# Attention and a mixture of experts on eight cores: four score banks, keys through the ring, another end of the last pair

## The chip, the cores and the metric

The kernel runs as one program on the 8 cores of one Trainium2 chip. Each core has its own engines: TensorE (PE, matrix products; its weight loads are PEld), VectorE (DVE), ScalarE (ACT), GpSimd (POOL) and the queue of SyncE (SP), which issues transfers. The metric is the device time of the slowest core, in microseconds.

## The reference

The input is x, 2048 tokens of 128 features. The output is x plus attention plus a mixture of experts, both of the layer norm of x.

```
qkv = x @ w_qkv.T;  q, k, v: 16 heads of 64
fenc = fourier @ w_fproj.T + b_fproj
q = q * cos + rotate_half(q) * sin + fenc
k = k * cos + rotate_half(k) * sin + fenc
attn = softmax(q @ k.T * 64 ** -0.5)
out = (attn @ v) @ w_out.T + b_out
logits = x @ w_router.T;  gates = softmax(logits), top 2 of 8 experts, with a capacity
hidden = silu(x @ w_gate.T);  y = sum over e of combine[:, e] * (hidden @ w_down[e].T)
```

## The kernel before

Every core computes 256 of the 2048 queries against all keys; keys and values of all heads are computed on each core. The heads go in 8 pairs (`PAIRS`), one head of a pair in rows 0 to 63 of a tile, the other in rows 64 to 127. The 2048 keys of a pair are walked through in 8 turns of 2 blocks of 128 keys, so there are 64 turns (`ALL`). The values that TensorE multiplies in one pass are rounded, and a product is made of three passes (high x high, high x low, low x high).

Kinds of events, each with a pair or a turn in its name:
- `S t`: scores of turn t, 16 matmuls on 64-row tiles into `scores_at`; ScalarE takes the exponential of 128x1024 into `probs` (L918; 4 slots); an adder, GpSimd as a rule, adds the probabilities up in `sums` (L512). `O t`: values, 8 matmuls on 64-column tiles into `oT`.
- `kk p c`: the keys of chunk c (512 of them, 4 chunks a pair), three matmuls of the whole array into `k_bank` in PSUM. VectorE then makes the product with the swapped sine (L1165, to `k_sin`), the product with the cosine (L1166) and the fencing add of `fenc` (L1173). SP moves `k_sin` to `k_turn` with four transfers that exchange the rows. `kf p c`: VectorE adds `k_turn` (L1180), ScalarE rounds into `kh` (L978). `kl p c`: VectorE takes what rounding left (L1186).
- `mx p c i h`: products of queries and keys for the running maximum, two matmuls on 64-row tiles at a time, each reduced by VectorE (L1211). After the last of a pair VectorE makes `mwide` from `mlead` and `mparts` (L1222), and TensorE turns it (`mq`).
- `v`: the values' projection; `qp`, `qs`, `qh`, `ql`: queries; `den p`, `oc p`, `pj p`: the sums of probabilities, the copy of `oT`, the output projection. `fold` adds the two halves of `sums`.
- `hd`, `lt`, `rank`, `ct`, `ex`: the experts, near the end.

Of the 8 banks of PSUM, `scores_at` has two, `oT` one, `k_bank` two and `ring` three. Every other product goes through the ring; `READER` names the engine that empties a bank, and a fill waits for the reader of what the bank held before (`wait_place`). `make_plan` gives each event a turn; `own_order` then makes the order of each engine, and `MOVES` shifts single events in it. Each engine works through its own list strictly in order, with semaphores between them.

Of the kernel before, what the change touches and what calls it, by code (L numbers as in the profile page):

```python
# [51 lines left out]
READER = {"xt": "act", "rk": "dve", "hd": "dve", "qp": "dve", "fe": "act", "mx": "dve", "mq": "turn",  # L52
# [12 lines left out]

def in_ring(ev):

    return ev[0] in READER and ev[0] != "xt"

# [46 lines left out]
DEN_AT, PROJ_AT = TURNS + 2, TURNS + 3  # L116
# [7 lines left out]
def make_plan():  # L124
# [57 lines left out]
    order = [("O", ALL - 2), ("dn",), ("O", ALL - 1), ("den", PAIRS - 1), ("oc", PAIRS - 1)]  # L182
    cols[ALL].sort(key=order.index)
    plan = {n - len(START): [ev] for n, ev in enumerate(START)}
    for t in sorted({*rows, *cols, *full}):
# [6 lines left out]
        if t % TURNS == TURNS - 1 and t < ALL:  # L192

            order = ("mx", "S")
            rows[t].sort(key=lambda ev: order.index(ev[0]))
            full[t].sort(key=lambda ev: ev[0] != "v")
            at_v = sum(ev[0] == "v" for ev in full[t])
            if t < ALL - 1:
                full[t].insert(at_v, ("mq", t // TURNS + 1))
# [37 lines left out]
PLAN = make_plan()  # L237
EVENTS = [ev for t in sorted(PLAN) for ev in PLAN[t]]
assert len(set(EVENTS)) == len(EVENTS)


def values_last(events):

    out = []
    for ev in events:
        at = len(out)
        if ev[0] == "mq" and ev[1]:
            while out[at - 1][0] == "v":
                at -= 1
        out.insert(at, ev)  # L250
    return out
# [16 lines left out]
def of_act(ev):  # L268
    return (ev[0] in ("S", "xt", "xl", "wh", "wf", "lv", "ln", "gh", "vw", "hd", "gx", "kf", "kn", "fe", "qh", "mq", "mr", "v", "oc")
            or ev == ("rank", 0) or ev[0] == "pj" and ev[1] < PAIRS - 1)  # L270


def of_dve(ev):
    return (ev[0] in ("ln", "lv", "wf", "rk", "kk", "kl", "qr", "qp", "mx", "hd", "lt", "rank", "ct", "ex", "den")
            or ev[0] == "kf" and ev[1] > 0 or ev in (("xt", 0), ("xl", 0), ("fold", PAIRS - 1))
            or ev[0] == "S" and ev[1] in DVE_ADDS or ev[0] == "pj" and ev[1] == PAIRS - 1)


def of_pool(ev):
    return ev[0] in ("S", "wl", "pj", "f3", "qs", "ql", "vl", "gl") or ev[0] == "fold" and ev[1] < PAIRS - 1  # L280
# [3 lines left out]
    "pe": (('mx', 1, 7, (2, 1, 0), -1), ('ex', 0, 0, (0,), -4), ('O', 5, 5, (6,), -6), ('S', 7, 7, (0,), 1),  # L284
           ('kf', 0, 0, (1,), -1), ('v', 2, 5, (6,), 1), ('v', 1, 7, (6,), -1), ('qp', 4, 4, (), 1), ('v', 0, 0, (4,), -2),
           ('v', 3, 3, (6,), 1),),
    "act": (('kf', 1, 7, (1,), 1), ('kf', 6, 6, (1,), 1),),
    "dve": (('kk', 1, 1, (2,), -1),),
    "pool": (),
# [20 lines left out]
ACT_EVENTS = own_order("act", values_last(EVENTS), of_act)  # L310
# [4 lines left out]
def fills():  # L315

    out = []
    for ev in PE_EVENTS:
        if ev[0] in READER:
# [58 lines left out]
def block_kernel(nc, x_in, w_in, wv_in, wf_in, wo_in, bo_in, wg_in, wd_in, cos_in, sin_in, swapped_in, four_in,  # L378
                 ident_in, tri_in, earlier_in, out):
    with ExitStack() as ctx:  # L380
# [31 lines left out]
        fenc = sb("fenc", [P, N])  # L412

# [981 lines left out]
```

## Time and profile before

| | before |
|---|---|
| median of 3 runs | 272.62 us (271.44 to 273.69) |
| the profiled execution | 274.31 us |
| its span on the slowest core | 272.5 us (cores: 266.8 to 272.5) |
| TensorE busy | 254.8 us, 94% |
| VectorE busy | 217.2 us, 80% |
| GpSimd busy | 173.9 us, 64% |
| ScalarE busy | 138.1 us, 51% |

The profile is of one execution. A group of instructions has a line and a tile in its name, with its number, busy time, mean duration and the idle time ahead of it. Times of the timeline are from the start of the span. Durations of matmuls overlap, since they are pipelined: how long one holds the engine is the distance to the next one's start. `PEclk` 1.00 is the full granted clock.

### The profile page before, as it was taken

The page shows a single profiled execution, that of the slowest core. Times are in us where ns is not written, and L with a number is a line of the kernel's source. Part 1 is how long each engine was busy: PE and PEld are TensorE (multiplying, and loading weights), DVE is VectorE, ACT ScalarE, POOL GpSimd, SP SyncE. Part 2 cuts the span into 40 slices and gives each one's busy share as a digit, 9 for nine tenths or more (in the row PEclk, how much of TensorE's full clock was granted, in tenths as well). Part 3 has the DMA queues.
Part 4 walks back from the last instruction along what each step waited for, and adds up shares of the span by engine and source line. Part 5 has one row for each costly group of instructions (what it writes and reads, how often), then busy time and mean ns, then how long its engine had stood idle before and what let it go on. Part 6 is the DMA issues. An engine that isn't in the chain of part 4 may idle for free.

```text
span 272.5 us, 6281 instructions; the slowest of 8 cores (266.8 to 272.5 us)
## 1 busy us (share of the span) xinstructions
PE 254.8 (94%) x2362; PEld 189.8 (70%) x2362; DVE 217.2 (80%) x427; ACT 138.1 (51%) x252; POOL 173.9 (64%) x118
## 2 busy tenths in 40 slices
PE   8599889999999989999999899999999999999993
PEld 8485456677677667876787678767876776677563
DVE  2569886898888888798879887988798878577662
ACT  2248566555546455645555465456555555563230
POOL 0114505578778695889587969796989677833720
PEclk9869999999999999999999999999999999999999
DMA  5999204212220212132113111221121114100000
GB/s 102 238 285 312 97 1 94 53 31 47 53 60 22 62 50 48 22 78 49 44 27 72 49 39 41 60 58 41 39 55 43 41 43 140 55 0 2 1 2 20
DMA packets 11534, 17.54 MB, mean 64 GB/s; under 512 B 2822, under 2 KB 5224, under 8 KB 11248
## 3 DMA queue, kind: packets, MB, share of 16 engines
q1 hardware_dynamic: 11504, 17.14, 25.1%
q8 instruction: 19, 0.31, 0.5%
q14 instruction: 11, 0.09, 0.1%
HBM read 9.00 MB, written 0.13 MB: 34 GB/s over the span
## 4 chain that ended last, share of the span: by engine, by line
PE 53%; DVE 23%; DMA 9%; issue 6%; SPq 5%; ACT 3%; DVEq 0%
PE ring L604 17%; PE scores_at L604 16%; PE oT L604 14%; DVE mparts L1211 7%; PE k_bank L604 6%; DMA k_turn<-k_sin 6%; SPq L575 4%; DVE k_sin L1165 3%; DMA probs<-in_x 3%; DVE k_bank L1180 3%; DVE k_bank L1166 2%; DVE mwide L1222 2%; DVE k_bank L1173 2%; DVE kl L1186 1%; ACT probs L918 1%
## 5 line engine op out<-in xcount | busy, mean ns | idle before, releaser
L512 POOL TENSOR_TENSOR sums<-sums,probs 128x1024 f32<-128x1024 f32 x45 | 107.3, 2384 | 24.1 <-ACT probs L918 19.9
L1211 DVE TENSOR_REDUCE mparts<-ring 128x1 f32<-128x512 f32 x128 | 82.1, 683 | 14.9 <-PE ring L604 14.6
L918 ACT ACTIVATE probs<-scores_at 128x1024 f32<-128x1024 f32 x64 | 66.0, 1031 | 52.7 <-PE scores_at L604 45.2
L604 PE MATMUL oT<-probs,v 128*64 128x256 f32 x512 | 63.0, 386 | 0.0
L604 PEld LDWEIGHTS oT<-probs,v 128*64 128x64 f32 x512 | 33.6, 136 | 20.9 <-issue 6.6
L604 PE MATMUL scores_at<-qh,kh 64*128 64x256 f32 x256 | 41.1, 316 | 0.7 <-ACT probs L918 0.6
L604 PE MATMUL scores_at<-qh,kl 64*128 64x256 f32 x256 | 36.3, 279 | 0.0
L604 PE MATMUL scores_at<-ql,kh 64*128 64x256 f32 x256 | 36.3, 278 | 0.0
L604 PE MATMUL scores_at<-mq,share 64*128 64x256 f32 x256 | 36.2, 278 | 0.0
L604 PEld LDWEIGHTS scores_at<-qh,kh 64*128 64x128 f32 x256 | 24.2, 185 | 12.0 <-issue 8.8
L604 PE MATMUL ring<-kh,qh 64*128 64x512 f32 x128 | 29.4, 452 | 3.0 <-ACT kh L978 1.7
L978 ACT CAST kh<-k_bank 128x512 fp32r<-128x512 f32 x32 | 18.9, 591 | 20.3 <-DVE k_bank L1180 16.7
L512 POOL TENSOR_TENSOR sums<-probs 128x1024 f32<-128x1024 f32 x7 | 16.8, 2397 | 17.3 <-ACT probs L918 17.3
L604 PEld LDWEIGHTS scores_at<-ql,kh 64*128 64x128 f32 x256 | 24.4, 186 | 0.7
L604 PEld LDWEIGHTS scores_at<-mq,share 64*128 64x128 f32 x256 | 24.5, 186 | 0.0
L604 PEld LDWEIGHTS scores_at<-qh,kl 64*128 64x128 f32 x256 | 24.4, 186 | 0.0
L1165 DVE TENSOR_TENSOR k_sin<-k_bank,swapped 128x512 f32<-128x512 f32 x28 | 19.2, 684 | 5.4 <-PE k_bank L604 5.4
L1166 DVE TENSOR_TENSOR k_bank<-k_bank,cos 128x512 f32<-128x512 f32 x32 | 22.1, 691 | 1.5 <-PE k_bank L604 1.5
L1180 DVE TENSOR_TENSOR k_bank<-k_bank,k_turn 128x512 f32<-128x512 f32 x28 | 19.4, 692 | 4.4 <-DMA k_turn<-k_sin 4.3
L604 PEld LDWEIGHTS ring<-kh,qh 64*128 64x128 f32 x128 | 12.4, 184 | 13.1 <-DVE mparts L1211 7.5
L1173 DVE TENSOR_TENSOR k_bank<-k_bank,fenc 128x512 f32<-128x512 f32 x28 | 19.6, 700 | 1.2
L604 PE MATMUL ring<-wvh,xh 128*128 128x256 f32 (+1 forms) x64 | 19.4, 303 | 0.2
(133 smaller groups left out, 423.7 us busy)
## 6 DMA issues: line engine op xcount, KB each, us to landing
k_turn<-k_sin SPq DMA_DIRECT2D x112, 64.0 KB, 2.1
probs<-in_x SPq DMA_DIRECT2D x4, 256.0 KB, 8.7
cos<-in_cos SPq DMA_DIRECT2D x4, 256.0 KB, 10.2
sin<-in_sin SPq DMA_DIRECT2D x4, 256.0 KB, 10.3
swapped<-in_swapped SPq DMA_DIRECT2D x1, 1024.0 KB, 13.5
swapped<-in_wd SPq DMA_DIRECT2D x1, 1024.0 KB, 5.0
probs<-in_four SPq DMA_DIRECT2D x4, 196.0 KB
w_raw<-in_w SPq DMA_DIRECT2D x5, 128.0 KB, 2.4
```

The source lines that it names most:

```text
L512: eng.tensor_tensor(to, to if n > 1 else old, new, ALU.add).then_inc(summed, 1)
L575: sp.dma_start(k_turns[n % 2][to:to + DH // 2, :], k_sins[n % 2][DH * h + 1 - half:DH * (h + 1):2, :])\
L604: return pe.matmul(o, l, r, start=start, stop=stop, skip_group_check=True)
L918: act.activation(probs[:, t % SLOTS, :, :, :].rearrange("p a b c -> p (a b c)"), scores_at[:, :, :].rearrange("p a b -> p (a b)"), ACT.Exp ...
L978: act.copy(kh[p % 2][:, CHUNK * c:CHUNK * (c + 1)], k_banks[n % 2][:, :]).then_inc(k_high_done, 1)
L1165: dve.tensor_tensor(k_sins[n % 2][:, :], k, swapped[:, at], ALU.mult).then_inc(k_sined, 1)
L1166: dve.tensor_tensor(k, k, cos[:, at], ALU.mult).then_inc(k_roped, 1)
L1173: dve.tensor_tensor(k, k, fenc[:, at], ALU.add).then_inc(k_fenced, 1)
L1180: dve.tensor_tensor(k, k, k_turns[n % 2][:, :], ALU.add).then_inc(k_summed, 1)
L1186: dve.tensor_tensor(kl[p % 2][:, at], k_banks[n % 2][:, :], kh[p % 2][:, at].bitcast(F32), ALU.subtract).then_inc(k_rest_done, 1)
L1211: dve.tensor_reduce(mparts[:, OWN_BLOCKS * h + i_q, c:c + 1], to[:, :], AX.X, ALU.max).then_inc(emptied["dve"], 1)
L1222: dve.tensor_tensor(mwide[:, :, :, :], lead, rest, ALU.max).then_inc(mwide_ready, 1)
```

## The change

1. `scores_at` gets four banks, so that two turns alternate; the scores of turn t wait for the exponential of t-2 (`exp_done, t - 1`) and no more for that of t-1. The first keys (pair 0) use the second pair of these banks as `k_bank`.
2. Keys of the pairs 1 to 7 take a bank of the ring. VectorE reads it twice (sine and cosine products) and frees it; the cosine product goes to `k_sums`, three parts of the `sin` table in SBUF. The fencing add, the turned sum, the rounding and the rest work there.
3. `rows_of_two_turns` puts the scores and maxima of turn t+1 right behind those of t. `MOVES` has new entries for all engines, and `values_last` goes.
4. The end of the last pair: its sums of probabilities are made 64 rows wide by matmuls with `ones` as weights, ahead of the last `O`; VectorE takes the reciprocal, multiplies `oT` by it (`oc`), and the projection is one matmul of the whole array for each block, added to `acc`. The second half of the output leaves on ScalarE's queue.
5. Small ones: the blocks of x are turned with `is_transpose`; one product of the fourier weights goes to GpSimd.

```diff
+def rows_of_two_turns(plan):
+    out = {t: list(evs) for t, evs in plan.items()}
+    for t in range(2, 61, 2):
+        rows = [ev for ev in out[t + 1] if ev[0] in ("S", "mx")]
+        out[t + 1] = [ev for ev in out[t + 1] if ev not in rows]
+        at = max(n for n, e in enumerate(out[t]) if e[0] in ("S", "mx")) + 1
+        out[t][at:at] = [("S", t + 1)] + [ev for ev in rows if ev[0] == "mx"]
+    return out
...
+        k_sums = [sin[:, CHUNK * s:CHUNK * (s + 1)] for s in (1, 2, 3)]
...
-        scores_at = ctx.enter_context(nc.psum_tensor("scores_at", [P, 2, TURN * OWN], F32))
+        scores_at = ctx.enter_context(nc.psum_tensor("scores_at", [P, 2, 2, TURN * OWN], F32))
-        k_banks = [bank(f"k_bank{i}") for i in range(2)]
+        k_banks = [scores_at[:, 1, i, :] for i in range(2)]
...
-                if t:
-                    pe.wait_ge(exp_done, t)
+                if t == 1:
+                    wait_low(pe, CHUNKS - 1)
+                if t >= 2:
+                    pe.wait_ge(exp_done, t - 1)
...
+                    dve.tensor_tensor(k_sins[n % 2][:, :], to[:, :], swapped[:, at], ALU.mult).then_inc(k_sined, 1)
...
+                    dve.tensor_tensor(here, to[:, :], cos[:, at], ALU.mult).then_inc(emptied["dve"], 1)
...
+                    dve.tensor_tensor(here, here, fenc[:, at], ALU.add).then_inc(k_fenced, 1)
...
-                    k = k_banks[n % 2][:, :]
+                    k = k_sums[(n - CHUNKS) % 3][:, :]
...
                     dve.tensor_tensor(k, k, k_turns[n % 2][:, :], ALU.add).then_inc(k_summed, 1)
...
-                    dve.tensor_tensor(kl[p % 2][:, at], k_banks[n % 2][:, :], kh[p % 2][:, at].bitcast(F32), ALU.subtract).then_inc(k_rest_done, 1)
+                    dve.tensor_tensor(kl[p % 2][:, at], k_sums[(n - CHUNKS) % 3][:, :], kh[p % 2][:, at].bitcast(F32), ALU.subtract).then_inc(k_rest_done, 1)
...
+                        for j in range(TURN):
+                            for h in range(2):
+                                last = mm(to[ROWS[h], 0:OWN], ones[:, 0:DH], probs[:, (ALL - 1) % SLOTS, h, j, :], start=False, stop=(j == 1))
...
+                    if p == PAIRS - 1:
+                        for i in range(OWN_BLOCKS):
+                            pe.wait_ge(o_copied, p + 1 + i)
+                            mm(slot(("pj", p, i))[:, 0:D], o_raw[:, P * i:P * (i + 1)], wo[:, p, :]).then_inc(filled, 1)
...
+                        dve.reciprocal(q_turn[:, :], to[:, 0:OWN]).then_inc(emptied["dve"], 1)
...
+                        dve.tensor_tensor(o_raw[:, at], oT[:, at], q_turn[:, at], ALU.mult).then_inc(o_copied, 1)
...
+                    dve.tensor_tensor(result[:, at], to[:, 0:D], acc[:, at], ALU.add).then_inc(result_ready, 1)
```

TensorE in the middle of the kernel before, from the maxima of one turn over the values to the scores of the next (`ring<-kh,qh` are the maxima, `oT` the values, `scores_at` the scores):

```order
L604 MATMUL ring<-kh,qh 128x512 x2
L604 MATMUL oT<-probs,v 64x256 x8
L604 MATMUL scores_at<-qh,kh 128x256 x2
L604 MATMUL scores_at<-ql,kh 128x256 x2
L604 MATMUL scores_at<-qh,kl 128x256 x2
L604 MATMUL scores_at<-mq,share 128x256 x2
```

And the changed kernel at the same place (`ring<-xh,wh` and its two fellows of 512 columns are the keys, `ring<-wvh,xh` begins the new values):

```order
L615 MATMUL ring<-kh,qh 128x512 x2
L615 MATMUL oT<-probs,v 64x256 x8
L615 MATMUL ring<-xh,wh 128x512
L615 MATMUL ring<-xl,wh 128x512
L615 MATMUL ring<-xh,wl 128x512
L615 MATMUL ring<-wvh,xh 128x256
```

The scores that stood behind the values now stand ahead of them, and what follows the values are keys.

VectorE in the middle of the kernel before, one chunk of keys and the end of a pair's maxima:

```order
L1180 TENSOR_TENSOR k_bank<-k_bank,k_turn 128x512
L1165 TENSOR_TENSOR k_sin<-k_bank,swapped 128x512
L1166 TENSOR_TENSOR k_bank<-k_bank,cos 128x512
L1173 TENSOR_TENSOR k_bank<-k_bank,fenc 128x512
L1211 TENSOR_REDUCE mparts<-ring 128x1 x2
L1186 TENSOR_TENSOR kl<-k_bank,kh 128x512
L1211 TENSOR_REDUCE mparts<-ring 128x1 x2
L1222 TENSOR_TENSOR mwide<-mlead,mparts 128x256
```

The changed kernel there (`sin` is the table whose parts are `k_sums`; L1173 is now the turned sum, L1179 the rest):

```order
L1179 TENSOR_TENSOR kl<-sin,kh 128x512
L1173 TENSOR_TENSOR sin<-sin,k_turn 128x512
L1157 TENSOR_TENSOR k_sin<-ring,swapped 128x512
L1162 TENSOR_TENSOR sin<-ring,cos 128x512
L1166 TENSOR_TENSOR sin<-sin,fenc 128x512
L1204 TENSOR_REDUCE mparts<-ring 128x1 x4
L1215 TENSOR_TENSOR mwide<-mlead,mparts 128x256
```

The four maxima stand together, the rest stands right ahead of the turned sum of the next chunk, and three operations of a chunk read two tiles in SBUF.

The end of TensorE's order before and after:

```order
L604 MATMUL oT<-probs,v 64x256 x4
L604 MATMUL ring<-ones,sums 64x1 x8
L604 MATMUL oT<-probs,v 64x256 x4
L604 MATMUL ring<-ones,probs 64x1 x16
L604 MATMUL ring<-wo,o_raw 128x128 x4
```

```order
L615 MATMUL oT<-probs,v 64x256 x4
L615 MATMUL ring<-sums,ones 64x256 x2
L615 MATMUL ring<-probs,ones 64x256 x4
L615 MATMUL oT<-probs,v 64x256 x4
L615 MATMUL ring<-wo,o_raw 128x128 x2
```

The sums from `probs` stand ahead of the last values, and are four wide matmuls where there were sixteen narrow ones.

## Rows read from the trace of the kernel before

**Rows 1.** The page, part 1: busy us, share of the span, instructions.
```profile
PE 254.8 (94%) x2362; PEld 189.8 (70%) x2362; DVE 217.2 (80%) x427; ACT 138.1 (51%) x252; POOL 173.9 (64%) x118
```
**Rows 2.** Stretches: us, PE, PEld, DVE, ACT, POOL busy (instructions), clock, DMA share, GB/s.
```profile
74.50:188.00 113.50, 109.50 (x1111) 83.06 (x1108) 98.70 (x166) 59.53 (x98) 89.39 (x57) 1.00 0.21 49
188.00:218.00 30.00, 29.91 (x298) 22.65 (x297) 26.19 (x45) 17.17 (x41) 24.61 (x16) 1.00 0.18 40
```
**Rows 3.** Timeline of TensorE: start, duration; from whole-array to 64-row tiles.
```profile
90.83 0.28 PE L604 MATMUL ring<-wvl,xh 128*128 128x256 f32 x1
90.94 0.28 PE L604 MATMUL ring<-wvh,xl 128*128 128x256 f32 x1
91.15 0.38 PE L604 MATMUL scores_at<-qh,kh 64*128 64x256 f32 x2
91.37 0.28 PE L604 MATMUL scores_at<-ql,kh 64*128 64x256 f32 x2
```
**Rows 4.** Waits: us in total, times, longest.
```profile
PE ring L604 <- DVE mwide L1222: 4.0, 6, 1.3
```
**Rows 5.** Groups by line, whole span: busy us, mean ns, idle before.
```profile
L918 ACT ACTIVATE probs<-scores_at 128x1024 f32<-128x1024 f32 x64 | 66.0, 1031 | 52.7 <-PE scores_at L604 45.2 <-POOL sums L512 7.4
...
L1173 DVE TENSOR_TENSOR k_bank<-k_bank,fenc 128x512 f32<-128x512 f32 x28 | 19.6, 700 | 1.2
...
L518 DVE TENSOR_TENSOR sums<-sums 128x512 f32<-128x512 f32 x1 | 0.7, 692 | 0.0
```
**Rows 6.** Timeline of VectorE within a chunk of keys.
```profile
171.28 0.70 DVE L1173 TENSOR_TENSOR k_bank<-k_bank,fenc 128x512 f32<-128x512 f32 x1
171.88 1.28 DVE L1211 TENSOR_REDUCE mparts<-ring 128x1 f32<-128x512 f32 x2
173.08 0.68 DVE L1186 TENSOR_TENSOR kl<-k_bank,kh 128x512 fp32r<-128x512 f32 x1
```
**Rows 7.** One tile's operations, mwide: ns min/median/max, first and last start.
```profile
L1222 DVE TENSOR_TENSOR mwide<-mlead,mparts x8: 424/757/1587, 38.7 to 236.3; 128x256 fp32r<-128x256 f32 x8
```
**Rows 8.** Timeline of VectorE and GpSimd around one of them.
```profile
151.52 2.37 POOL L512 TENSOR_TENSOR sums<-sums,probs 128x1024 f32<-128x1024 f32 x1
...
152.59 1.59 DVE L1222 TENSOR_TENSOR mwide<-mlead,mparts 128x256 fp32r<-128x256 f32 x1
```
**Rows 9.** Timeline of both engines at 248 us.
```profile
248.18 1.55 DVE L512 TENSOR_TENSOR sums<-probs 128x1024 f32<-128x1024 f32 x1
248.72 1.59 POOL L1300 TENSOR_TENSOR acc<-acc,parts 128x256 f32<-128x256 f32 x1
```
**Rows 10.** One line's operations, L1186: ns min/median/max.
```profile
L1186 DVE TENSOR_TENSOR kl<-k_bank,kh x28: 678/681/692, 47.6 to 236.6; 128x512 fp32r<-128x512 f32 x28
```
**Rows 11.** Groups by line in the stretch 74.5 to 188.
```profile
L1300 POOL TENSOR_TENSOR acc<-acc,parts 128x256 f32<-128x256 f32 x8 | 5.9, 735 | 2.0 <-ACT parts L1023 1.6
L518 POOL TENSOR_TENSOR sums<-sums 128x512 f32<-128x512 f32 x4 | 5.1, 1272 | 0.0
L1222 DVE TENSOR_TENSOR mwide<-mlead,mparts 128x256 fp32r<-128x256 f32 x4 | 4.6, 1151 | 0.1
```
**Rows 12.** One line's operations, L512 on GpSimd: ns min/median/max, starts.
```profile
L512 POOL TENSOR_TENSOR sums<-sums,probs x45: 2349/2388/2409, 51.7 to 258.4; 128x1024 f32<-128x1024 f32 x45
L512 POOL TENSOR_TENSOR sums<-probs x7: 2386/2398/2405, 46.4 to 216.2; 128x1024 f32<-128x1024 f32 x7
```
**Rows 13.** Timeline of the tail.
```profile
264.39 1.08 PE L604 MATMUL oT<-probs,v 128*64 128x256 f32 x8
...
265.30 0.58 PE L604 MATMUL ring<-ones,sums 128*64 128x1 f32 x16
...
269.07 0.61 DVE L1259 SCALAR_TENSOR_TENSOR result<-ring,inverse,acc 128x128 f32<-128x128 f32 x2
```
**Rows 14.** Timeline of the start.
```profile
8.15 1.13 PE L604 MATMUL scores_at<-ident,probs 128*128 128x128 f32 x8 [0.19 <-DVE probs L1067]
...
12.12 0.68 DVE L1143 TENSOR_TENSOR xl<-scores_at,xh 128x512 fp32r<-128x512 f32 x1
```

More of the change, by code:

```diff
@@ L63, in reader, with is_read_by_event @@
     return "low" if ev == ("xt", 0) else READER[ev[0]]
+def is_read_by_event(ev):
+    return ev[0] in READER and not (ev[0] == "kk" and ev[1] == 0)
 def in_ring(ev):
-    return ev[0] in READER and ev[0] != "xt"
+    return is_read_by_event(ev) and ev[0] != "xt"
 def adder(t):
@@ L196, in make_plan @@
             full[t].sort(key=lambda ev: ev[0] != "v")
-            at_v = sum(ev[0] == "v" for ev in full[t])
+            full[t].sort(key=lambda ev: ev[0] != "kk")
             if t < ALL - 1:
-                full[t].insert(at_v, ("mq", t // TURNS + 1))
+                full[t].insert(sum(ev[0] == "kk" for ev in full[t]), ("mq", t // TURNS + 1))
         if t < TURNS:
@@ L234, in side_by_side @@
     return row + rest + [keys, values]
-PLAN = make_plan()
+def rows_of_two_turns(plan):
[6 more added lines that the diff above has]
+    return out
+PLAN = rows_of_two_turns(make_plan())
 EVENTS = [ev for t in sorted(PLAN) for ev in PLAN[t]]
 assert len(set(EVENTS)) == len(EVENTS)
[L242 to L251, printed above, removed]
 JOINT = {ev[1:3]: ("v", *ev[3:5]) for ev in EVENTS if ev[0] == "ka"}
@@ L595, in _ @@
                     load(wd[:, :, :], wd_in, down_here)
-            for i in range(OWN_BLOCKS):
-                sp.wait_ge(result_ready, i + 1)
-                load(out[:, i, :], result[:, D * i:D * (i + 1)], out_there)
+            sp.wait_ge(result_ready, 1)
+            load(out[:, 0, :], result[:, 0:D], out_there)
             sp.wait_ge(out_there, 16 * OWN_BLOCKS)
@@ L712, in folded_sums, with keys @@
                         last = halves(to[:, 2 * i_q + h:2 * i_q + h + 1], sums[:, p % 2, h, 0, P * i_q:P * (i_q + 1)], ones[:, 0:1],
-                                      start=(i_q == 0 and h == 0), stop=stop)
+                                      start=(i_q == 0 and h == 0))
                 return last
+            def keys(p, c, to):
+                w, at = slice(P * K, P * (K + 1)), slice(CHUNK * c, CHUNK * (c + 1))
+                return three(to[:, :], wh[p % 2][:, w], wl[p % 2][:, w], xh[:, at], xl[:, at])
             def fill(ev):
@@ L754, in fill @@
                     last = three(to[:, :], wh[p % 2][:, w], wl[p % 2][:, w], xh[:, at], xl[:, at])
+                elif kind == "kk":
+                    if ev[2] == 0:
+                        pe.wait_ge(wl_done, ev[1] + 1)
+                    last = keys(*ev[1:], to)
                 elif kind == "qp":
@@ L1033, in _ @@
                 handle(ev)
+            act.wait_ge(result_ready, OWN_BLOCKS)
+            act.dma_start(out[:, 1, :], result[:, D:2 * D]).then_inc(out_there, 16)
         @block.vector
```

177 lines of the change are left out of this document (69 added, 108 removed), and 12 rows, old and new, of the table MOVES.

## The prediction

> **What bounds the kernel now.** I began with the busy shares of the page: TensorE is busy for 94% of the span, VectorE for 80%, GpSimd for 64% [rows 1]. By stretches, the middle of the kernel is four head pairs in 113.5 us, 28.4 us each, with TensorE busy for 109.5 us of them, VectorE for 98.7 and GpSimd for 89.4 [rows 2]. So TensorE bounds a pair (27.4 us of 28.4), VectorE stands 3.7 us behind it (24.7), GpSimd 6 us (22.3). The change lightens TensorE; the question is what it does to the two behind it.
>
> **TensorE's order.** In two turns the old order is scores and maxima (64-row tiles), values (64-column tiles), maxima and scores (rows), keys and new values (whole array): four changes of the array's shape. The new one is scores, maxima, scores, maxima, then values, then keys: three. The timeline shows what a change costs: starts of like matmuls are 0.12 us apart (90.83 to 90.94), but from the last whole-array one to the first of 64 rows it is 0.21, and from that one to the next 0.22 [rows 3]. That is 0.09 + 0.10, say 0.2 us a change. Counted over both orders of events, 148 changes become 131: 17 x 0.2 = 3.4 us. TensorE's waits for `mwide` were 4.0 us in all [rows 4]; `mq` now stands behind `O` and keys, about 2.6 us after the last maxima instead of 1.7, so most of it could go. A second pair of score banks costs no operation.
>
> **VectorE's operands: the step that decides.** The old fencing add, turned sum and rest (L1173, L1180, L1186) read the key bank in PSUM and one SBUF tensor. The new ones read `k_sums`, which is a part of the `sin` table in SBUF, and `fenc`, `k_turns` or `kh`, also in SBUF. So 3 operations for each of 28 key chunks, 84 in all, change from one SBUF input to two. Their own length does not change: an add with two SBUF inputs of 128x512 took 0.692 us at the end, where GpSimd does nothing, the old fencing add 0.70 and the old rest 0.68 [rows 5, 6]. They start 0.60 us apart when nothing holds them [rows 6].
>
> But beside a working GpSimd such an operation waits. The kernel before has one: `mwide`, with both inputs in SBUF. Its eight times run from 0.424 to 1.587 us [rows 7]. At 152.59 it began while GpSimd's add of 151.52 (2.37 us, so until 153.89) was running, and it ended at 154.18, 0.29 us behind that add; its 256 columns had waited for the whole rest of it [rows 8]. The reverse is there too: an `acc` add of GpSimd, 0.735 us as a rule, began at 248.72 within VectorE's add of 248.18 to 249.73 and took 1.59 [rows 9]. The operations with one PSUM input show none of this: 0.678 to 0.692 us over all 28 rests [rows 10].
>
> The Trainium skill, "SBUF — State Buffer", section "Who interferes with whom", says that a VectorE instruction with two SBUF inputs contends with a GpSimd instruction that reads SBUF, and that the later one is blocked for the whole of the other. The trace agrees, both ways (1.587 and 1.59 us). By the rule alone, with the two kinds of work never at once, a pair is 29.2 us or more; by the mean wait of `mwide` in the rows it is 24.0 + 13 x 0.73 = 33.5.
>
> **How much it waits.** Per pair of heads 12 such operations and `mwide` now queue on VectorE, whose own work there is 24.7 less the 0.7 us that `mwide` waited on average in these stretches (mean 1.151 against 0.424 [rows 7, 11]): 24.0 us. I sized it in two ways.
> First by shares. Three quarters of GpSimd's time are its adds of 2.39 us [rows 12] (24 + 4 of them, 67 of 89.4 us), the rest shorter operations (the fold of 1.27 us, adds of 0.74 [rows 11]). Who arrives at random inside them finds half of one left, on average about 1.0 us. With a pair lasting L, GpSimd is at work for 22.3/L of it: L = 24.0 + 13 x 1.0 x 22.3/L, which gives L = 33.
> Second by a walk over one pair, in the new orders, with these durations (0.60 a slot of VectorE, 0.55 after a release, 2.39 an add, 1.03 an exponential [rows 5, 6, 12]). From one turned sum `kf` at 0: sine, cosine and fence products end at 2.4, four maxima at 4.8; the casts and both exponentials let GpSimd add from 3.3 to 5.7 and, behind the first rest, again from 6.25 to 8.5. The two rests `kl` stand together in this period: the first waits 0.9 us, the second 2.25, and the next `kf` begins at 9.05. The other three periods came to 9.7, 7.75 and 6.6 us, since `kl` and `kf` stand in a row there and GpSimd's second add gets between them. Sum 33.1 us, with 9.9 us of waiting over 13 operations.
> Behind a late `kf` waits the cast of `kh` on ScalarE, behind that in its queue the next exponential, and on TensorE the maxima; the ring's banks for key chunks wait for VectorE too. So VectorE's lateness is the pair's lateness, and TensorE's savings turn into idle time there.
> I take 33.0 a pair: +4.6 on 28.4, or +1.15 a chunk. The first two of 28 chunks are made before GpSimd's first add at 46.4 [rows 12]: 26 x 1.15 = +29.9. The stretch 188 to 218 already took 30.0 [rows 2], so 1.6 comes off: **+28.3 us**.
> Bounds: below, the two kinds of work could interleave without a gap, and GpSimd is the bound: 22.3 + 12 x 0.55 + 0.3 = 29.2 a pair, +0.8 x 6.5 = +5. Above, every operation waits 1.0 us, though GpSimd's share falls: 37 a pair, +56. I stay in the middle because the share rule and the walk agree and neither knows of a reason for lockstep.
>
> **The rest.** In the last stretch, without keys, three changes of shape fewer: -0.6. Tail: the sums of the last pair now stand ahead of `O 63`. From the scores' last product: `O 62` (0.91 us to the next matmul), six sums matmuls of 64 columns at 0.23 each (1.4), `O 63` (0.9), two products (0.3 each, from the pair L1259 that took 0.61), a projection (0.3), an add (0.3) and gaps of about 0.5: the second half is there at 264.39 + 4.7 = 269.1, where it was at 269.68, and it leaves on a second queue [rows 13]: -0.9 in all. The fp32 transposes at the start become true transposes; that can save up to 0.8 us each, but the rounding's rest waited in VectorE's queue until 12.12 behind the statistics, long after the transpose of 8.15 [rows 14]: I take 0, with 2 us as its bound. The fourier weights' product on GpSimd: 0.3 us off VectorE, hidden.
> Sum: 28.3 - 0.6 - 0.9 = +26.8. The profiled execution took 274.3 (272.5 of span, 1.8 around it): 301.1. It stands 1.7 above the median of 272.6; on the median it is 299.4, **300 us**.
>
> **Rivals.**
> *The waits overlap with idle time or the interleaving is near perfect* (GpSimd-bound): 272.6 + 5 - 1.5 = 276. For it: VectorE idles 3.7 us a pair. Against: `kl` and `kf` adjacent, so that an add gets between them. 0.14.
> *The other side, faster: the contention costs nothing that shows*, because the operations fall where GpSimd rests (6 us a pair), and TensorE stays the bound. Then 3.4 + about 3 of the 4.0 us + 0.9 come off: 272.6 - 7.3 = 265. It decides if VectorE's waits stay below its slack, 3.7 us a pair or 0.3 us an operation; `mwide` waited 0.7. 0.14.
> The Trainium skill, "TensorEngine Tiling (Array Packing)", section "Key Properties", says that changing the tiling mode drains the engine; by it fewer changes are a gain wherever TensorE is the bound. The trace agrees with 0.2 us a change, and by it alone the result is this rival's.
> *The ring is too narrow as well*: three banks now hold keys too, and TensorE waits for readers that themselves wait; a period adds half a microsecond on top: 28 x 0.5 = 14, 314 us and up. 0.06 above the range.
> The forecast itself, 285 to 320 us: 0.66.
>
> **How the numbers follow.** Likeliest 300, its own range 285 to 320. The range is 275 to 322: it takes in the GpSimd-bound case and leaves out the faster one (0.14) and a few in a hundred above. About 1% is what a measurement of this kernel can tell from no change. Faster by over 1%: 0.14. Within 1% (up to 275.3): 0.06, from the edge of the GpSimd-bound case. Slower by over 1%: 0.80.
>
> **What would show it.** The means of the fence add, turned sum and rest rise from 0.69 to about 1.4 us with minima at 0.69 and maxima near 3; VectorE busy near 95% in the middle; GpSimd's adds no longer within 2.35 to 2.41 but some up to 2.9; TensorE idle about 6 us a pair; pairs of 33 us. If these operations stay at 0.69 with GpSimd beside them, the main step is wrong and the time is near 265. If they are long and a pair still takes 29, the waits fell into idle time.

## The result, and the profile after

The changed kernel takes 332.2 us (median of 4 runs, 331.1 to 333.0) against 272.4 for the kernel before: 1.216 times [1.211, 1.221], 60 us more. The forecast was slower, at 300 us with a range of 275 to 322: the sign was right, the size was not, and the time lies outside the range. Some executions run slower, with a lower granted clock on the cores of one half of the chip; medians here are of all executions, ratios and their intervals of the others alone.

| | before | after |
|---|---|---|
| span on the slowest core | 272.5 us | 329.8 us |
| TensorE busy, mean granted clock on the slowest core | 254.8 us (94%), 0.986 | 274.0 us (83%), 0.928 |
| VectorE busy | 217.2 us (80%) | 280.2 us (85%) |
| GpSimd busy | 173.9 us (64%) | 186.3 us (56%) |

The busy shares of the page after, as [rows 1]:

```profile
PE 274.0 (83%) x2306; PEld 201.2 (61%) x2306; DVE 280.2 (85%) x426; ACT 138.6 (42%) x251; POOL 186.3 (56%) x119
```

The profiled execution took 331.6 us. VectorE has 63 us more to show for one operation less, and yet it is not full. Which operations grew stands in the groups of the page (line, engine, tile, shapes, count, busy us, mean ns, idle before); L1166 is the fencing add, L1173 the turned sum, L1179 the rest, as [rows 5] and [rows 10] were before:

```profile
L1204 DVE TENSOR_REDUCE mparts<-ring 128x1 f32<-128x512 f32 x128 | 82.2, 684 | 16.5 <-PE ring L615 16.3
...
L1173 DVE TENSOR_TENSOR sin<-sin,k_turn 128x512 f32<-128x512 f32 x28 | 46.3, 1654 | 2.9 <-DMA k_turn<-k_sin 2.8
...
L1179 DVE TENSOR_TENSOR kl<-sin,kh 128x512 fp32r<-128x512 f32 x28 | 43.5, 1564 | 0.0
...
L1166 DVE TENSOR_TENSOR sin<-sin,fenc 128x512 f32<-128x512 f32 x28 | 22.6, 808 | 1.2
```

And from the views of one line's or one tile's operations (ns min/median/max), GpSimd's adds in the last row, as [rows 7] and [rows 12]:

```profile
L1173 DVE TENSOR_TENSOR sin<-sin,k_turn x28: 677/1382/2877, 44.8 to 287.0; 128x512 f32<-128x512 f32 x28
```
```profile
L1179 DVE TENSOR_TENSOR kl<-sin,kh x28: 679/1214/2898, 50.3 to 294.7; 128x512 fp32r<-128x512 f32 x28
```
```profile
L1215 DVE TENSOR_TENSOR mwide<-mlead,mparts x8: 424/1404/2535, 38.1 to 294.0; 128x256 fp32r<-128x256 f32 x8
```
```profile
L524 POOL TENSOR_TENSOR sums<-sums,probs x45: 2348/2367/2815, 54.5 to 317.3; 128x1024 f32<-128x1024 f32 x45
```

The minima are the old lengths, and the maxima are 2.1 to 2.2 us longer, nearly an add of GpSimd (2.37). These three lines and `mwide` take 123.6 us (46.3 + 43.5 + 22.6 + 11.2), before 64.6 (19.4 + 19.1 + 19.6 + 6.5): 59.0 us of waiting more, in 92 operations. (On the other seven cores they take 125.7 to 128.7 us.) The operations that still have an input in PSUM, as the maxima, kept their 684 ns.

All of the loss lies between the first `mwide` and the last. The windows of that stretch, seven pairs of heads, of the kernel before and then of the changed one (us; PE, PEld, DVE, ACT, POOL busy with their instructions; clock, DMA share, GB/s; other borders than [rows 2]):

```profile
38.68:236.28 197.60, 190.91 (x1894) 143.99 (x1894) 169.55 (x286) 106.28 (x190) 151.06 (x95) 1.00 0.22 52
```
```profile
38.09:294.00 255.91, 212.22 (x1894) 158.56 (x1894) 227.63 (x285) 107.87 (x190) 162.84 (x95) 0.92 0.16 40
```

On this core the stretch is 58.3 us longer, VectorE is busy 58.1 us more in it, and its idle time (stretch less busy time) is where it was: 28.0 us before (197.6 - 169.6), 28.3 after. But the slowest core is the extreme here. The same stretch on core 0:

```profile
38.60:291.80 253.20, 208.42 (x1891) 154.71 (x1891) 231.14 (x286) 107.96 (x190) 162.53 (x95) 0.93 0.17 41
```

Over all eight cores, VectorE is busy for 227.6 to 232.0 us (median 230.9) and idle for 18.6 to 28.3 us (median 21.7); before it was busy for 169.2 and idle for 26.8 to 28.0. The stretch is 252.1 us in the median, 36.0 us a pair, and 36.6 on the slowest core, where the forecast had 33. That is the finding to explain: the forecast's pair has no idle time of VectorE in it, and 2.7 to 4.0 us a pair are still there.

The timeline of the slowest core shows how they arise, for VectorE with ScalarE's cast, TensorE's keys and GpSimd:

```profile
165.71 3.46 DVE L1179 TENSOR_TENSOR kl<-sin,kh 128x512 fp32r<-128x512 f32 x2
...
169.09 0.68 DVE L1173 TENSOR_TENSOR sin<-sin,k_turn 128x512 f32<-128x512 f32 x1
169.69 0.17 DVE L1249 RECIPROCAL inverse<-ring 128x4 f32<-128x4 f32 x1
169.80 0.62 ACT L965 CAST kh<-sin 128x512 fp32r<-128x512 f32 x1 [1.17 <-DVE sin L1173]
...
169.92 0.53 PE L615 MATMUL ring<-xh,wh 128*128 128x512 f32 x1 [1.90 <-DVE inverse L1249]
...
171.34 0.69 DVE L1157 TENSOR_TENSOR k_sin<-ring,swapped 128x512 f32<-128x512 f32 x1 [0.69 <-PE ring L615]
...
172.66 0.69 DVE L1166 TENSOR_TENSOR sin<-sin,fenc 128x512 f32<-128x512 f32 x1
...
173.26 1.54 POOL L1295 TENSOR_TENSOR acc<-acc,parts 128x256 f32<-128x256 f32 x2 [4.64 <-ACT parts L1010]
...
174.27 2.57 DVE L1204 TENSOR_REDUCE mparts<-ring 128x1 f32<-128x512 f32 x4 [0.91 <-PE ring L615]
...
175.15 5.16 POOL L524 TENSOR_TENSOR sums<-sums,probs 128x1024 f32<-128x1024 f32 x2 [0.34 <-ACT probs L902]
...
177.98 2.88 DVE L1173 TENSOR_TENSOR sin<-sin,k_turn 128x512 f32<-128x512 f32 x1
```

Two rests need 3.46 us beside GpSimd's adds. Behind them everybody waits in turn: TensorE for a bank of the ring that a late reciprocal frees (1.90), VectorE for the keys that TensorE could only then make (0.69), and again for the maxima (0.91), while GpSimd stands idle for 4.64 us: what it would add (`parts`, then the exponentials) waits on ScalarE for products that TensorE makes behind the late keys. Then both exponentials come close together, GpSimd has 5.16 us of adds in one piece, and the next turned sum waits behind it: 2.88. The same in the list of waits (us in total, times, longest), where TensorE's longest entry before was `mwide` with 4.0 [rows 4]:

```profile
ACT kh L965 <- DVE sin L1173: 60.7, 24, 4.8
...
ACT probs L902 <- PE scores_at L615: 35.0, 40, 8.7
...
PE ring L615 <- DVE sin L1162: 18.3, 14, 2.2
DVE mparts L1204 <- PE ring L615: 16.3, 23, 1.9
```

In the kernel before the same entries had 16.7, 45.2, 0.5 (for the key bank) and 14.6 us. So it is the cast and TensorE that wait longer now; VectorE's own wait for the maxima, the largest part of its idle time, was there before and has stayed.

### The profile page after: what moved, and what is told of

Read it like the earlier page. It is cut to its first block, busy times and chain, and to the rows that moved or that the text cites. A ratio compares the mean times of both kernels' runs of the same rounds, so it can differ in the third digit from the quotient of the medians.

```text
span 329.8 us, 6163 instructions; the slowest of 8 cores (323.5 to 329.8 us)
## 1 busy us (share of the span) xinstructions
PE 274.0 (83%) x2306; PEld 201.2 (61%) x2306; DVE 280.2 (85%) x426; ACT 138.6 (42%) x251; POOL 186.3 (56%) x119
## 4 chain that ended last, share of the span: by engine, by line
DVE 39%; PE 37%; issue 13%; DMA 6%; SPq 2%; ACT 2%; POOL 1%; DVEq 0%; ACTq 0%
PE ring L615 17%; PE scores_at L615 12%; DVE mparts L1204 11%; DVE sin L1173 10%; PE oT L615 7%; DVE kl L1179 4%; DVE k_sin L1157 4%; DMA probs<-in_x 3%; DVE sin L1162 3%; DMA k_turn<-k_sin 3%; DVE sin L1166 2%; SPq L587 1%; DVE mwide L1215 1%; SPq L537 1%; ACT kh L965 1%
## 5 line engine op out<-in xcount | busy, mean ns | idle before, releaser
L1204 DVE TENSOR_REDUCE mparts<-ring 128x1 f32<-128x512 f32 x128 | 82.2, 684 | 16.5 <-PE ring L615 16.3
L615 PE MATMUL oT<-probs,v 128*64 128x256 f32 x512 | 67.9, 405 | 0.0
L615 PE MATMUL ring<-kh,qh 64*128 64x512 f32 x128 | 34.1, 514 | 29.5 <-DVE sin L1162 15.8
L1173 DVE TENSOR_TENSOR sin<-sin,k_turn 128x512 f32<-128x512 f32 x28 | 46.3, 1654 | 2.9 <-DMA k_turn<-k_sin 2.8
L1179 DVE TENSOR_TENSOR kl<-sin,kh 128x512 fp32r<-128x512 f32 x28 | 43.5, 1564 | 0.0
L965 ACT CAST kh<-sin 128x512 fp32r<-128x512 f32 x28 | 17.4, 620 | 60.7 <-DVE sin L1173 60.7
L615 PEld LDWEIGHTS scores_at<-qh,kh 64*128 64x128 f32 x256 | 27.6, 205 | 6.6 <-issue 4.1
L1295 POOL TENSOR_TENSOR acc<-acc,parts 128x256 f32<-128x256 f32 x14 | 10.7, 767 | 36.1 <-ACT parts L1010 35.5
L615 PE MATMUL ring<-xh,wh 128*128 128x512 f32 (+1 forms) x43 | 21.1, 490 | 8.9 <-DVE inverse L1249 7.6
L615 PEld LDWEIGHTS scores_at<-ql,kh 64*128 64x128 f32 x256 | 27.7, 205 | 1.1
L615 PEld LDWEIGHTS scores_at<-qh,kl 64*128 64x128 f32 x256 | 27.8, 206 | 0.0
L1166 DVE TENSOR_TENSOR sin<-sin,fenc 128x512 f32<-128x512 f32 x28 | 22.6, 808 | 1.2
```

The source lines that it names most:

```text
L615: return pe.matmul(o, l, r, start=start, stop=stop, skip_group_check=True)
L965: act.copy(kh[p % 2][:, CHUNK * c:CHUNK * (c + 1)], (k_sums[(n - CHUNKS) % 3] if p else k_banks[n % 2])[:, :]).then_inc(k_high_done, 1)
L1166: dve.tensor_tensor(here, here, fenc[:, at], ALU.add).then_inc(k_fenced, 1)
L1173: dve.tensor_tensor(k, k, k_turns[n % 2][:, :], ALU.add).then_inc(k_summed, 1)
L1179: dve.tensor_tensor(kl[p % 2][:, at], k_sums[(n - CHUNKS) % 3][:, :], kh[p % 2][:, at].bitcast(F32), ALU.subtract).then_inc(k_rest_done, 1)
L1204: dve.tensor_reduce(mparts[:, OWN_BLOCKS * h + i_q, c:c + 1], to[:, :], AX.X, ALU.max).then_inc(emptied["dve"], 1)
```

## The experiments

Two theories stood at the start. **The port** (P): VectorE's operations with two inputs in SBUF wait for GpSimd, and that is the loss. **The order** (R): two turns in a row, keys in a ring of three banks, bring TensorE and the readers of the ring into each other's way. Later a third question came: why the waits cost nearly their full length, though VectorE had idle time.

| kernel | us | ratio to before |
|---|---|---|
| before, sums of the keys in SBUF | 340.6 | - |
| after, narrow adds | 283.0 | 1.038 [1.028, 1.048] |
| before, narrow adds | 269.8 | 0.990 [0.982, 0.998] |
| after, adds in halves | 314.9 | 1.158 [1.146, 1.171] |
| after, hardly any GpSimd | 270.1 | 0.991 [0.987, 0.995] |
| before, hardly any GpSimd | 269.6 | 0.990 [0.984, 0.996] |
| before, one more operation a chunk | 280.8 | 1.031 [1.024, 1.038] |
| before, three more | 317.3 | 1.164 [1.158, 1.171] |
| after, TensorE kept awake | 346.3 | 1.271 [1.262, 1.280] |
| before, new tail | 272.5 | 0.999 [0.996, 1.003] |
| that, with true transposes | 274.5 | 1.006 [1.002, 1.010] |
| that, `mwide` with a scalar | 299.9 | 1.102 [1.097, 1.108] |

### One part alone: the sums of the keys in SBUF

```diff
-                    dve.tensor_tensor(k, k, cos[:, at], ALU.mult).then_inc(k_roped, 1)
+                    here = k_sums[(n - CHUNKS) % 3][:, :] if p else k
...
+                    dve.tensor_tensor(here, k, cos[:, at], ALU.mult).then_inc(k_roped, 1)
...
-                        dve.tensor_tensor(k, k, fenc[:, at], ALU.add).then_inc(k_fenced, 1)
+                        dve.tensor_tensor(here, here, fenc[:, at], ALU.add).then_inc(k_fenced, 1)
...
-                    k = k_banks[n % 2][:, :]
+                    k = k_sums[(n - CHUNKS) % 3][:, :]
```

The cast and the rest read these parts too, and a part is written again only when the rest of the chunk that it held before is done.

> The kernel before, with one part of the change alone: from pair 1 on the cosine product is written to the same three parts of the sin table in SBUF, and the fencing add, the turned sum, the rounding and the rest work there. TensorE's order, the banks and the ring are untouched. Theory P (port: an operation of VectorE with two SBUF inputs waits for GpSimd's operation): the three operations rise from 0.69 to 1.1 to 1.7 us in the mean, 84 of them wait some 55 us in all, and the time is 305 to 330. Theory R (ring and order: the loss comes from keys in a ring of three banks and from the two turns in a row): 272 to 276.

340.6 us is the median of 6 runs (338.3 to 351.9), and there is no interval for the ratio; the shortest is still 66 us above the kernel before, and above the 305 to 330 that were expected. The order, the banks and the tail are those of before, and yet this one part costs as much as the whole change and some more. The turned sum and the rest in its groups:

```profile
L1186 DVE TENSOR_TENSOR sin<-sin,k_turn 128x512 f32<-128x512 f32 x28 | 56.9, 2033 | 2.0 <-DMA k_turn<-k_sin 2.0
...
L1192 DVE TENSOR_TENSOR kl<-sin,kh 128x512 fp32r<-128x512 f32 x28 | 36.4, 1299 | 0.2
```

With the fencing add (755 ns) and `mwide` (1204) they wait 59.4 us more than before, where some 55 were expected. The new order and the ring are not needed for the loss. That it is larger than the whole change's is not more waiting but more idle time: VectorE idles for 28.4 to 36.1 us between the first `mwide` and the last, over the cores. Why is open.

### GpSimd's adds made narrow, in both kernels

```diff
-            eng.tensor_tensor(to, to if n > 1 else old, new, ALU.add).then_inc(summed, 1)
+            some = slice(0, 32) if n > 1 and adder(t) == "pool" else slice(0, 2 * TURN * OWN)
+            eng.tensor_tensor(to[:, some], (to if n > 1 else old)[:, some], new[:, some], ALU.add).then_inc(summed, 1)
```

> The changed kernel, where GpSimd adds up only 32 of the 1024 columns of the probabilities in every turn but the first of a pair (the rest is left out of the sums). All other work and all waits stay. Theory P: the three operations of VectorE fall back to 0.7 to 0.9 us and the time to 268 to 280. Theory R: it stays above 310, since GpSimd was not the bound (56% busy).

> The control: the kernel before with the same narrow adds of GpSimd. Both theories: GpSimd was not what TensorE waited for, so 268 to 272; mwide falls to 0.42 us each and gives back up to 4 us. Against e2 it shows what the ring, the order of two turns and the tail are worth when no one waits for GpSimd: theory P expects e2 up to 7 us faster, theory R expects e2 slower by tens of microseconds.

Both kernels leave out most of the sums of probabilities, so their output is not the reference's; they stand for their time alone. The changed kernel falls to 283.0, and its four kinds of operations to 79.0 us. That is just above theory P's range (268 to 280) and far from theory R's, but against its control it is 13.2 us slower and not up to 7 us faster. The operations are still 17.5 us longer than in the control (61.5 us), since beside the adds that stayed wide, one a pair, and GpSimd's other work they can wait. Whether that explains the 13.2 us is tried below, with hardly any work on GpSimd.

### The same adds in two halves

```diff
+            parts_of = (slice(0, TURN * OWN), slice(TURN * OWN, 2 * TURN * OWN)) if adder(t) == "pool" else (slice(0, 2 * TURN * OWN),)
+            for some in parts_of:
+                last = eng.tensor_tensor(to[:, some], (to if n > 1 else old)[:, some], new[:, some], ALU.add)
```

> The changed kernel, where GpSimd makes each add of 1024 columns as two of 512, with the same result. GpSimd works a little longer (two of 1.27 for 2.39). Theory P: a waiting operation of VectorE finds on average half of 1.27 us left instead of half of 2.39, so the waits of some 55 us fall by 40 to 50%, and the time by 15 to 35 us, to 297 to 317. Theory R: the same time as the changed kernel, 332, or slower.

The result is the same sums, and 17 us come back (332.2 to 314.9), though GpSimd is busy for 201.8 us instead of 186.3. The waits are 47.9 us in all on the slowest core, 11 less than in the changed kernel; in the median of the cores the four kinds of operations fall from 127.3 to 111.5 us, and the stretch from the first `mwide` to the last by 15 us. A wait now ends with a half add: `mwide` has a maximum of 953 ns instead of 2535, the turned sum 1803 instead of 2877.

```profile
L1176 DVE TENSOR_TENSOR sin<-sin,k_turn x28: 676/1756/1803, 43.1 to 269.5; 128x512 f32<-128x512 f32 x28
```

So the length of the other engine's instruction bounds a wait. The sum fell by a fifth to a quarter and not by the 40 to 50% expected, though: half of the turned sums now wait almost as long as they can (median 1756), and the fencing add waits more often than with whole adds (median 1090 ns instead of 693).

### Hardly any work on GpSimd, in both kernels

```diff
+            some = slice(0, 32) if (n > 1 or p > 1) and adder(t) == "pool" else slice(0, 2 * TURN * OWN)
...
+                    w = slice(0, 32)
+                    pool.tensor_tensor(acc[:, w], acc[:, w], parts[:, h, w], ALU.add).then_inc(parts_added, 1)
```

The same is done to GpSimd's other operations of the pairs (`wl`, the queries' sums, the fold). These kernels, too, leave out work and have no valid output.

> The changed kernel with nearly all of GpSimd's work in the later pairs left out: from pair 2 on its adds take 32 of 1024 columns, the folds 16 of 256 a head, the weights' rests, the query sums and rests 32 columns, and the adds into acc 32. So GpSimd holds nothing for long. Every wait and all work of the other engines stay. Theory P (port): the three operations of VectorE fall to 0.69 to 0.75 us in the later pairs, and the time is within 4 us of e6, its control, or below it. Theory R (ring and order cost by themselves): 8 us or more above e6, as e2 was 13 us above e3.

> The control for e5: the kernel before with the same GpSimd work left out. Both theories: 266 to 270, as e3 (269.8) or a little less.

With GpSimd quiet the two kernels take the same time within the measurement, and the operations with two inputs in SBUF take 0.70 to 0.77 us on average. In the first two pairs, where GpSimd still has some work, single ones take up to 2.5 us. From the third `mwide` on none waits for more than 0.3 us; the windows from there to the last, five pairs, of the changed kernel and then of the other:

```profile
98.19:231.14 132.95, 131.50 (x1363) 101.99 (x1361) 119.10 (x201) 76.22 (x140) 18.62 (x69) 1.00 0.22 55
```
```profile
96.25:232.32 136.07, 134.65 (x1362) 101.69 (x1361) 116.39 (x200) 74.66 (x141) 17.15 (x68) 1.00 0.21 53
```

TensorE is busy for 99% of both windows. A pair takes 26.6 us in the changed kernel and 27.2 in the other, 3.1 us less for the five, and TensorE is busy for 3.15 us less with the same matmuls. The timeline has 66 changes of the array's shape there against 81, 15 fewer. The first pair takes 2.5 us more than in the other kernel (32.7 against 30.3), so nothing of this is left in the whole time. The order and the ring cost nothing that can be measured. The Trainium skill, "TensorEngine Tiling (Array Packing)", section "Key Properties", says that a change of tiling mode drains the engine; these two runs agree, with 0.2 us for each change less, as [rows 3] had it.

### VectorE's idle time: one and three more operations a chunk, without contention

```diff
                     dve.wait_ge(k_fenced, n + 1 - CHUNKS)
+                    for again in range(3):
+                        dve.tensor_reduce(spare[:, 3 * n + again:3 * n + again + 1], k, AX.X, ALU.max)
```

The first kernel has it once, the second three times as here. The operation reads PSUM alone and took 681 and 680 ns on average in the two. It stands ahead of the turned sum, where the waits of the changed kernel are.

> The kernel before with one more operation on VectorE for each of the 28 chunks of keys, right ahead of the turned sum: a maximum over the key bank in PSUM into a spare column, 0.60 us a slot, 16.8 us in all; GpSimd is not touched. It measures what VectorE's slack of 3.7 us a pair is worth. Theory L (slack absorbs: a pair was TensorE's, and 2.4 us a pair fit into VectorE's idle time): 272 to 277. Theory C (chain: turned sum, cast, maxima and their reduction follow each other, so an operation ahead of the turned sum comes on top): 283 to 292.

> As e7, with three added maxima per chunk instead of one: 28 x 3 x 0.60 = 50.4 us of work on VectorE, 7.2 us a pair, spread evenly and with no wait for GpSimd. It is the dose near that of the changed kernel's waits (59 us). Theory S (the slack is small and used up once: e7's 16.8 us cost 8.4, so some 8 us are absorbed and the rest comes on top): 310 to 318. Theory H (half of any added work is absorbed, as in e7): 296 to 300. If it is S, the amount of waiting explains the changed kernel's time to within 10 us; under H the waits must do something more than take time.

One of them (0.60 us a slot, 16.8 in all) costs 8.4 us, half of it; that lies between the ranges of both theories (272 to 277, 283 to 292). Three (50.4) cost 45 us, as theory S has it. The windows from the first `mwide` to the last, of one more and of three more:

```profile
36.94:242.00 205.06, 193.78 (x1895) 144.73 (x1895) 183.42 (x314) 105.23 (x190) 150.86 (x95) 1.00 0.20 50
```
```profile
37.07:279.40 242.33, 203.36 (x1894) 149.29 (x1894) 215.31 (x369) 104.53 (x190) 150.81 (x95) 0.96 0.17 43
```

The same stretch in all the kernels that bear on it, in us, the median of the eight cores of one execution and, for the idle time, their range:

| kernel | stretch | VectorE busy | VectorE idle |
|---|---|---|---|
| before | 196.5 | 169.2 | 27.3 (26.8 to 28.0) |
| before, one more operation a chunk | 205.1 | 183.7 | 21.6 (21.4 to 21.8) |
| before, three more | 241.2 | 215.3 | 25.8 (24.9 to 27.4) |
| after, hardly any GpSimd | 193.2 | 173.4 | 19.9 (19.0 to 20.7) |
| after, adds in halves | 237.2 | 216.0 | 20.7 (16.7 to 23.7) |
| after | 252.1 | 230.9 | 21.7 (18.6 to 28.3) |

In the old order VectorE gives up 6 us of idle time for the first 14 us of busy time and has 4 of them back after the next 32. In the new order its idle time is 19.9 us with hardly any waiting and 21.7 with 57 us more of busy time. So the new order by itself idles 7 us less than the old, and the waits then used up nothing: they came wholly on top. In the runs with added operations GpSimd is busy for 150.8 us as before, `mwide` (0.90 us at most) is the only one of these operations that can wait for it, and the order and the banks are the old ones. So it takes neither contention nor the new order for VectorE to get longer and to keep most of its idle time. The runs show the amount; that the cause is a chain in which VectorE waits for engines that wait for it is read from the timeline above. TensorE's clock and busy time go the same way as in the changed kernel (203.4 us at 0.96).

### TensorE kept busy while it waits

```diff
+                    if i_q == 0 and h == 0 and p:
+                        keep_awake(to, 6)
                     if i_q == 0 and h == 0:
```

> The changed kernel, where TensorE makes 12 short products of 256 columns into the bank of the maxima ahead of its wait for the rounded keys, for each chunk from pair 1 on; their results are overwritten. 28 x 6 x 2 of them at 0.12 us are 20 us of work at most, mostly in time in which TensorE waits (6 us a pair). Here 6 stand ahead of the first half of a pair of maxima alone. Theory K (the lower granted clock, 0.93 against 0.99, is a good part of the loss): the clock goes back above 0.97 and the time falls by 5 us or more. Theory W (the clock costs little, since TensorE waits for VectorE anyway): within 3 us of 332 or slower by up to 10.

It is six products a chunk, 168 in all. The time grew by 14 us over the changed kernel, more than either theory allowed, at a granted clock of 0.944 to 0.968 over the cores where that has 0.928 to 0.956. So little of the clock was won back, and VectorE waited longer for the maxima (38.0 us instead of 16.3), which now stood behind those products. What the lower clock costs by itself is not separated by this.

### The tail, the transposes, and a try at `mwide`

The first is the kernel before with the change's new tail, the second adds the true transposes, the third makes `mwide` of four `tensor_scalar` of 64 columns, with `mlead` as the scalar of each partition.

```diff
-                        last = mm(to[:, P * j:P * (j + 1)], x[:, PER * c + j, :], ident[:, :], start=(j == 0), stop=False)
+                        last = pe.matmul(to[:, P * j:P * (j + 1)], x[:, PER * c + j, :], ident[:, :], start=(j == 0), stop=False,
+                                         is_transpose=True, skip_group_check=True)
...
-                        dve.tensor_tensor(mwide[:, :, :, :], lead, rest, ALU.max).then_inc(mwide_ready, 1)
+                                ins = dve.tensor_scalar(mwide[:, i, half, :], mparts[:, at, c:c + 1].to_broadcast([P, DH]), mlead[:, at:at + 1], None, ALU.max)
```

> The kernel before with the new end of the last pair alone: the last sums as wide matmuls ahead of the last values, reciprocal and scaling ahead of the projection, one projection matmul a block, the second half of the output on ScalarE's queue. The prediction's term: 0.9 us faster, 271.5 against 272.4. The rival: the wide matmuls and the reciprocal of 256 columns cost what they save, within 0.3 us.

> As e9, and the sixteen fp32 products that turn the blocks of x are true transposes. The prediction's term for them: 0, with up to 2 us. If the start is bound by the transfers of x and by VectorE's queue: the same as e9 within 0.3 us. If TensorE bounds the stretch from 15 to 35 us: 1 to 2 us faster than e9.

> As e10, and mwide, the one operation of the kernel before with two inputs of full width in SBUF, is made by four operations of 64 columns with one tensor input and the other maximum as a scalar for each partition. If only a second tensor in SBUF has to wait for GpSimd, the four take 0.2 us each at any time, TensorE's waits for mwide (4.0 us) fall to about 2, and it is 1 to 2.5 us faster than e10. If the scalar's read or the operation's mode has to wait as well, single ones take up to 2 us and it is no faster.

The tail is worth nothing that can be measured, as the rival had it. The timeline of VectorE shows a cost that stands against the saving, the same in both kernels that have it (here the first of the three):

```profile
266.32 1.76 DVE L1257 RECIPROCAL q_turn<-ring 128x256 f32<-128x256 f32 x1 [2.26 <-PE ring L603]
268.11 0.49 DVE L1270 TENSOR_TENSOR o_raw<-oT,q_turn 128x128 f32<-128x128 f32 x2
269.04 0.51 DVE L1273 TENSOR_TENSOR result<-ring,acc 128x128 f32<-128x128 f32 x2 [0.45 <-PE ring L603]
```

The reciprocal of 128x256 takes 1.76 us; that of 128x4, whose place it takes, 0.17. The transposes are shorter (four in 0.60 us, eight in 1.05 before), but the kernel is 0.7% slower with them than with the tail alone and not faster (1.006 and 0.999; their intervals just touch); why is open. The third was an improvement by intent and failed:

```profile
L1230 DVE TENSOR_SCALAR mwide<-mparts,mlead x32: 242/250/2398, 36.6 to 256.2; 128x64 fp32r<-128x64 f32 x32
```

One of 64 columns takes 0.24 us as a rule and up to 2.4, and the four of a pair took 3.92 us at 127.41; TensorE waited 12.2 us for them in all. They stand beside two adds of GpSimd (125.74 to 130.60). This form waits for GpSimd too, though only one of its inputs is a tensor and the other a scalar for each partition. The kernel is 25 us slower for 9 us that VectorE is longer on this line; TensorE's granted clock was 0.88 to 0.96 over the cores, and how much of the rest that makes is open. No version with the full result beat the kernel before by more than the measurement can tell.

## Why the prediction was wrong in size and right in sign

**Shapes on TensorE: right in price.** 0.2 us a change, and 17 changes fewer, which the traces count too (159 and 142 by the tile column). It shows where VectorE is not late (26.6 us a pair against 27.2), and is idle time in the changed kernel, as forecast: TensorE idles there for 6.2 us a pair, forecast about 6.

**That the operations wait, and how much: right in the sum.** Forecast were 9.0 by the shares and 9.9 us by the walk for a pair's 13 operations, with minima of 0.69, maxima near 3 and adds up to 2.9. Measured: turned sums 26.9 us over their old length, rests 24.4, fencing adds 3.0, `mwide` 7.8 over 8 x 0.424; in all 62 us, 8.9 a pair over seven pairs, maxima 2.88 and 2.90, adds up to 2.82. The forecast let all of them wait alike, to means of about 1.4 us; they came to 1.65, 1.56 and 0.81, and that the total fits is in part luck. The Trainium skill, "SBUF — State Buffer", section "Who interferes with whom", says that a VectorE instruction with two SBUF inputs contends with a GpSimd instruction that reads SBUF. The runs agree: moving that one thing in the old kernel, and quieting GpSimd in the new one, show it from both sides (340.6 and 270.1 us).

**"L = 24.0 + 13 x 1.0 x 22.3/L": the step that failed.** It takes a pair to be VectorE's own work and its waits and nothing else, so that the idle time of about 4 us goes to zero ("VectorE's lateness is the pair's lateness, and TensorE's savings turn into idle time there"). The walk had the same gap: it let each operation of VectorE begin as soon as the one ahead was done, with keys, casts and maxima always there. Measured in the median core are 230.9 us of busy time and 21.7 of idle in seven pairs: own work and waits 33.0 a pair, the very number forecast, and 3.1 on top. On the slowest core, which sets the time, it is 32.5 and 4.0. The quiet kernel shows that 19.9 us of this idle time belong to the new order even without waits, and the one with three more operations that it takes no contention to keep it.

How the missing 30 us of the stretch (forecast +28.3, measured +58.3 on the slowest core) come together: 28.3 are idle time; 3.9 were taken off for two early chunks and for the long stretch from 188 to 218, and did not show; 1.2 come from a pair of 28.4 where the seven average 28.2; against this, busy time is 3.4 below 7 x 33.0. With the idle time of the kernel before left standing the same sum gives 272.6 + 28.3 + 28.0 - 1.5 = 327.4 us; with the 19.9 of the new order, 319.3. That the first comes so near the 332.2 is in part luck, since only one core of eight idles that long. The formula itself, with the 3.7 us of idle time that it dropped, gives L = 27.7 + 13 x 1.0 x 22.3/L, or 35.8 a pair.

**The narrow ring, the rival at 314 and up: its time, not its cause.** TensorE does wait for readers of the ring, 18.3 us for the cosine product. But the kernel with the old two key banks lost as much (340.6), and with GpSimd quiet the ring costs nothing that can be measured (270.1 against 269.6).

**The two lower rivals fell.** The faster one at 265 was not reached even with a quiet GpSimd (270.1): of its 7.3 us, the 3.1 that fewer changes of shape save in five pairs are shown, and the first pair takes 2.5 of them back. The GpSimd-bound one at 276 needed the two engines to interleave, and in 165 to 181 they take turns in long pieces.

**The tail: size off.** From the first product of `O 62` to the end it was 8.1 us [rows 13] and is 7.8: -0.3, not -0.9. The reciprocal, which had no price of its own in the sum, takes 1.76 us, and the terms that the sum lists add up to 4.9 us, not 4.7. Alone the tail gives 0.999 [0.996, 1.003], which is no change. **The transposes** were taken at 0 with a gain of up to 2 us as the bound; on top of the tail they made it 0.7% slower. The fourier product was not tried by itself.

**VectorE at 95%** was forecast for the middle and was 89% (227.6 of 255.9) on the slowest core, 92% in the median; this is the sign that tells the failed step from the others.

## What to carry to other kernels

Before a VectorE operand goes from PSUM to SBUF, count what GpSimd runs beside it: here three operations of 0.69 us a chunk came to 0.81, 1.56 and 1.65 beside adds of 2.4 us, and halving those adds gave back 17 us of 60. When an engine gets longer that both waits and is waited for, add its new time to the pair as it stands, with its idle time in it, and take off only what a controlled run shows to be slack: of 16.8 us added, half was absorbed, of 50.4 only 5. And look at the other cores before a single one's balance is explained: the slowest core's idle time was the extreme of the eight.

## What the runs showed of the hardware that was not expected

- The fencing add, with both inputs in SBUF as well, waits little (808 ns on average, 3.0 of 54.3 us). Between the turned sum and it stand the sine and cosine products, so when the turned sum has waited an add out, GpSimd has often no new exponential yet; the one at 172.66 in the timeline falls into GpSimd's idle time from 168.6 to 173.3. That reading is argued from the rows, not tried.
- A `tensor_scalar` of 64 columns with one SBUF tensor and a scalar pointer took up to 2.4 us beside GpSimd's adds instead of 0.24; up to that run only operations with two tensors in SBUF were seen to wait.
- The reciprocal of 128x256 takes 1.76 us, 3.6 times the two 128x128 products behind it together (0.49).
- TensorE, which was at a granted clock of 1.00 in the middle before, is at 0.92 there now, with 1894 matmuls in both and fewer changes of shape busy for 212.2 us instead of 190.9. In the timeline the scores that follow its wait of 1.90 us (until 169.92) are 0.21 us apart, and from 173.84 on 0.11, which are the two levels of 1.2 and 2.4 GHz:

```profile
172.90 0.42 PE L615 MATMUL scores_at<-mq,share 64*128 64x256 f32 x2
173.11 0.42 PE L615 MATMUL scores_at<-qh,kh 64*128 64x256 f32 x2
...
174.07 0.28 PE L615 MATMUL scores_at<-qh,kh 64*128 64x256 f32 x2
174.18 0.29 PE L615 MATMUL scores_at<-ql,kh 64*128 64x256 f32 x2
```

How much of VectorE's idle time this slower TensorE makes, by bringing keys and maxima later, stays open: the one run that was to raise the clock hardly did. With GpSimd quiet VectorE idled for 19.9 us in the new order at a clock of 0.99 to 1.00, so most of it needs no slower TensorE.
